# Attention stage: sums of squares on VectorE instead of GpSimd, and normalising on ScalarE instead of VectorE

### Which function is being tuned?

```python
def feature_map(x):
    return jnp.exp(-jnp.square(x) * 0.5)

def attention(x, Wq, bq, Wk, bk, Wv, bv, Wo, bo):      # 16 heads of 16
    q = feature_map(x @ Wq + bq)
    k = feature_map(x @ Wk + bk)
    v = x @ Wv + bv
    coeff = jnp.sum(q * k, axis=-1, keepdims=True)      # per head
    return (coeff * v) @ Wo + bo

x = x + 0.5 * ffn(layernorm(x), ...)                    # 8 experts, top 1, capacity 641
x = x + attention(layernorm(x), ...)
x = x + 0.5 * ffn(layernorm(x), ...)                    # same weights
```

### Which lines change?

The normalised tile is (x - mean) * rstd. Before, VectorE computed it in four instructions for each chunk. Now VectorE computes -mean * rstd for the four tiles in one small instruction, and ScalarE computes x * rstd + shift in four activations. The two additions q² + k² of each chunk go from GpSimd to VectorE, at two places in its order. The expert stages are as they were.

```diff
+        shift = sb("shift", [P, TC])
...
 GpSimd
-            def pair(c, m):
-                pool.wait_ge(a_ev, 6 * c + 2 * m + 2)
-                g_.tensor_tensor(sqq[:, m, :], sqq[:, m, :], sqk[:, m, :], ALU.add).then_inc(a_pair, 1)
             for s in range(-2, C + 4):
                 if 0 <= s + 1 < C:
                     add_bo(s + 1)
-                if 0 <= s < C:
-                    pair(s, 0)
-                if 0 <= s < C:
-                    pair(s, 1)
                 if 0 <= s + 2 < C:
                     rstd(a_ve, a_rs, s + 2, s + 2)
...
 ScalarE
+                def z_norm(c):
+                    act.wait_ge(a_nm, c + 1)
+                    after(act, a_t, KD * c)
+                    for i in range(TC):
+                        t = TC * c + i
+                        q = s_.activation(za[:, i, :], xe[:, t, 0:D], ACT.Identity, bias=shift[:, i:i + 1],
+                                          scale=xe[:, t, RSTD:RSTD + 1])
+                    q.then_inc(a_z, 1)
...
-                for s in range(-1, C + 3):
+                for s in range(-2, C + 3):
...
                         values(s)
                         head_exp(s, 1)
+                    if 0 <= s + 2 < C:
+                        z_norm(s + 2)
...
 VectorE
-            def ln_norm(c, n, rs, z, zdone):
-                dve.wait_ge(rs, n + 1)
-                for i in range(TC):
-                    t = TC * c + i
-                    q = v_.tensor_scalar(z[:, i, :], xe[:, t, 0:D], xe[:, t, MEAN:MEAN + 1],
-                                         xe[:, t, RSTD:RSTD + 1], ALU.subtract, ALU.mult)
-                q.then_inc(zdone, 1)
+            def z_shift(c):
+                dve.wait_ge(a_rs, c + 1)
+                after(dve, a_z, c)
+                ts = slice(TC * c, TC * c + TC)
+                v_.scalar_tensor_tensor(out=shift[:], in0=xe[:, ts, MEAN], scalar=-1.0, in1=xe[:, ts, RSTD],
+                                        op0=ALU.mult, op1=ALU.mult).then_inc(a_nm, 1)
+
+            def pair(c, m):
+                dve.wait_ge(a_ev, 6 * c + 2 * m + 2)
+                v_.tensor_tensor(sqq[:, m, :], sqq[:, m, :], sqk[:, m, :], ALU.add).then_inc(a_pair, 1)
...
                     if prev:
                         o_lo(s - 1, 1)
+                    if now:
+                        pair(s, 0)
                     if new:
                         for i in range(TC):
                             tile_moments(s + 2, s + 2, a_st, a_ag, 1, i)
...
                         z_lo(s + 1)
                     if now:
                         e_lo(s, 0)
+                        pair(s, 1)
                     if far and s - 3 < C - 1:
                         add_rows(n)
...
                         if new and h == 0:
-                            after(dve, a_t, KD * (s + 2))
-                            ln_norm(s + 2, s + 2, a_rs, za, a_z)
+                            z_shift(s + 2)
```

More of the change, by code:

```diff
@@ L210, in macaron @@
         rt_at, rt_row, rt_acc = sem("rt_at"), sem("rt_row"), sem("rt_acc")
+        a_nm = sem("a_nm")
         a_t, a_zh, a_zl, a_bo = sem("a_t"), sem("a_zh"), sem("a_zl"), sem("a_bo")
```

### What did one profiled run look like?

The page is one execution under the profiler, slowest core; times in us unless marked ns, Lnnn a source line. Parts: engine busy times, 40 slices in busy tenths (PEclk is TensorE's granted clock), DMA queues, the critical chain, the costliest instruction groups (busy, mean ns, idle before and its releaser), DMA issues.

```text
span 742.5 us, 14995 instructions
## 1 busy us (share of the span) xinstructions
PE 657.2 (89%) x4651; PEld 621.8 (84%) x4652; DVE 478.7 (64%) x1287; ACT 398.7 (54%) x805; POOL 290.0 (39%) x262
## 2 busy tenths in 40 slices
PE   5993999999999997499898889765999999999993
PEld 5882999999999997387687777654999999999992
DVE  3675685686677665657976765542668666856841
ACT  2213766767668765166533454112857776756740
POOL 3114234445447423345323222015244666445322
PEclk9998899999999999599987988756999999999997
DMA  8325242443343342700110101124133335235000
GB/s 275 130 116 159 87 145 68 153 121 109 123 156 102 103 137 86 263 22 29 58 59 28 55 33 58 57 90 131 44 130 104 119 123 166 86 98 165 22 24 15
DMA packets 32954, 75.15 MB, mean 101 GB/s; under 512 B 8708, under 2 KB 23180, under 8 KB 28160
## 3 DMA queue, kind: packets, MB, share of 16 engines
q1 hardware_dynamic: 24192, 58.02, 23.6%
q0 software_dynamic: 8704, 16.41, 6.8%
HBM read 55.98 MB, written 23.31 MB: 107 GB/s over the span
## 4 chain that ended last, share of the span: by engine, by line
PE 77%; DVE 12%; DMA 5%; issue 4%; ACT 1%; POOL 0%; SPq 0%; DVEq 0%; POOLq 0%; ACTq 0%
PE bank L1000 22%; PE bank L1002 21%; PE bank L1001 21%; PE bank L1034 6%; PE bank L1005 4%; DVE stats L605 2%; DVE xe L933 1%; PE bank L1093 1%; DMA xg<-xe,row_idx 1%; DMA xe<-x 1%; DVE ranks L675 1%; DMA xe<-xg,row_idx 1%; DMA xg<-xe 1%; DVE arena L916 1%; DVE lo_part L920 1%
## 5 line engine op out<-in xcount | busy, mean ns | idle before, releaser
L452 ACT ACTIVATE xe<-bank,b1s 128x256 f32<-128x256 f32 (+1 forms) x256 | 126.8, 495 | 94.9 <-PE bank L1002 94.7
L762 DVE TENSOR_TENSOR lo_part<-xe,hi_part 128x256 fp32r<-128x256 f32 (+1 forms) x256 | 112.3, 453 | 100.7 <-ACT hi_part L458 100.4
L1000 PE MATMUL bank<-w2h,hi_part 128*128 128x256 f32 (+1 forms) x584 | 165.8, 284 | 0.2 <-DVE lo_part L762 0.2
L1001 PE MATMUL bank<-w2l,hi_part 128*128 128x256 f32 (+1 forms) x584 | 164.6, 282 | 0.0
L1002 PE MATMUL bank<-w2h,lo_part 128*128 128x256 f32 (+1 forms) x584 | 164.4, 281 | 0.0
L1000 PE MATMUL bank<-zth,w1h 128*128 128x256 f32 (+1 forms) x512 | 153.9, 301 | 2.7 <-DVE ztl L753 2.7
L1002 PE MATMUL bank<-zth,w1l 128*128 128x256 f32 (+1 forms) x512 | 153.1, 299 | 0.0
L1001 PE MATMUL bank<-ztl,w1h 128*128 128x256 f32 (+1 forms) x512 | 152.6, 298 | 0.0
L357 POOL DMA_INDIRECT xe<-xg,row_idx x96 | 116.1, 1210 | 52.4 <-issue 28.4
L458 ACT CAST hi_part<-xe 128x256 fp32r<-128x256 f32 (+1 forms) x256 | 110.3, 431 | 13.2 <-ACT xe L452 2.9
L1000 PEld LDWEIGHTS bank<-w2h,hi_part 128*128 128x128 f32 (+1 forms) x584 | 108.7, 186 | 1.4 <-issue 0.8
(11 more groups left out here) (126 smaller groups left out, 1100.7 us busy)
## 6 DMA issues: line engine op xcount, KB each, us to landing
raw<-w SPq DMA_DIRECT2D x32, 1024.0 KB, 5.3
xg<-xe SPq DMA_DIRECT2D x4, 1040.0 KB, 3.9
xg<-xe SPq DMA_DIRECT2D x8, 520.0 KB, 2.6
xe<-x SPq DMA_DIRECT2D x8, 512.0 KB, 9.0
xe<-xg SPq DMA_DIRECT2D x8, 512.0 KB, 7.1
out<-xe SPq DMA_DIRECT2D x8, 512.0 KB, 2.9
xe<-b SPq DMA_DIRECT2D x16, 128.0 KB, 3.4
xe<-xg,row_idx POOLq DMA_INDIRECT x96, 5.0
```

The lines of the kernel that those rows point to most:

```text
L452: s_.activation(h, bank[2 + i % 4][:, 0:c1 - c0], ACT.Gelu, bias=b1s[:, x.b, f:f + 1]).then_inc(e_g, 1)
L762: v_.tensor_tensor(hl[:, f, c0:c1], hbuf[:, i % NH, 0:c1 - c0], hh[:, f, c0:c1].bitcast(F32), ALU.subtract).then_inc(e_hl, 1)
L1000: t_.matmul(o, ah, bh, start=first, stop=False)
L1001: t_.matmul(o, ah, bl, start=False, stop=False)
```

### How long did it take before?

| | us |
|---|---|
| median of 3 runs | 742.62 |
| the profiled execution | 744.19 |
| its span | 742.5 |
| PE / DVE / ACT / POOL busy in 400 to 420 us | 18.55 / 16.18 / 9.49 / 7.70 |
| L410 POOL `pair`, 128x512, mean of one (370 to 485 us) | 1.301 |
| L629 DVE normalising, 128x256, mean of one (same stretch) | 0.405 |
| L567 ACT copy, 128x512 from SBUF, mean of one (same stretch) | 0.620 |
| L564 ACT exponential, 128x512 from SBUF, mean of one (same stretch) | 0.632 |
| L458 ACT copy, mostly 128x256 from SBUF, mean of one (page) | 0.431 |

### What was expected?

TensorE and VectorE were taken to limit each other in turn in the attention stage. VectorE's path +0.5, normalising off the chain -1.5 and the start +0.6 made -0.4 us; predicted 742.4 us, range 739.0 to 746.5 us.

### What happened to the run time?

The kernel now needs 0.57% more time.

| | before | after |
|---|---|---|
| median of 14 runs each, us | 743.67 (741.04 to 748.07) | 746.71 (742.60 to 749.97) |
| ratio, 95% interval | | 1.0057 (1.0037 to 1.0076) |
| the profiled execution, its span, us | 744.19, 742.5 | 746.33, 744.6 |
| busy DVE / ACT / POOL, us | 478.7 / 398.7 / 290.0 | 474.3 / 414.9 / 266.6 |
| granted clock of TensorE, mean | 0.926 | 0.934 |

The ratio makes 743.67 x 0.0057 = 4.2 us, with 2.8 to 5.7 us by its interval; the medians lie 3.0 us apart. VectorE has less to do than before, and the time is still longer.

A forecast was written before the change was run, and what follows sets the result against it.

The forecast's parts named there:

- The step that failed: Attention stage, VectorE's path to the routing-row update: as long as before within 0.1 us a chunk, at most +0.5 us.
- The rival that it named: Attention stage: VectorE, ScalarE and TensorE's logits wait on each other, 0.8 us each chunk, low clock, 749 us; slower: chance 0.25.
- The normalising off the chain at full clock: Before the second addition to the rows: up to 1.1 us may go, probably 0.6 in two or three chunks, -1.5 us.
- The start: Start of the stage, path bare: 1.39 us on VectorE becomes a small instruction, 1.7 us on ScalarE and a hand-over, +0.6 us.
- ScalarE's price: Normalising on half-idle ScalarE: about 4 x 0.43 us a chunk, done well before the transposes want the result.

### Why the prediction missed

- **The main cause.** The change forecast as a draw (742.4 us, 739.0 to 746.5) came out at 746.71 us against 743.67 us, ratio 1.0057 (1.0037 to 1.0076). About 1 us of the distance to the forecast is the kernel before, whose median was 742.62 us in three runs and 743.67 us in fourteen; that is no part of the loss. The cause of the loss is one wait in the step of the last chunk. VectorE adds q² + k², ScalarE takes the exponential and copies it, and VectorE waits 1.35 us for that; behind the wait stand a subtraction, the second addition, and only then the update of the routing rows that TensorE's router logits need. TensorE is idle 2.01 us there instead of 0.39 us. With that update moved ahead of the other two in this one step, all engines keeping their work, the kernel took 744.05 us, ratio 1.0005 (0.9985 to 1.0025). With the last chunk's two additions on GpSimd and the other fourteen on VectorE it took 742.70 us, ratio 0.9987 (0.9966 to 1.0007).
- **The step that failed.** The prediction said that VectorE's path from the last addition to the rows of one step to that update keeps its length, within 0.1 us a chunk over five chunks. Measured from start to start, it went from 13.58 to 13.47, 13.60 to 13.47 and 13.61 to 13.46 us in three of them: the sum was about right there, since two additions of 0.69 us came and, in the one looked at closely, the two subtractions beside GpSimd's additions fell from 1.06 and 1.64 to 0.67 and 0.68 us. In the last but one, where GpSimd had slowed only one subtraction (1.59 us), it went from 12.13 to 12.68 us, and in the last from 10.78 to 12.40 us, 1.62 us more: two additions at 0.60 us from start to start and the wait of 1.35 us came, and a wait of 0.94 us for TensorE went. The prediction took the sum of one ordinary step for all. It did so with the wait as well: before the logits TensorE waited 2.17, 1.48, 1.19, 0.73 and 0.39 us in the five chunks of the kernel before, and not 1.48 us in each. In an ordinary step the statistics and low parts of the next chunk lie between the addition and the use of its exponential and hide ScalarE's 1.3 us; the last chunk has no next one. And in that step of the kernel before the subtraction was not slowed (0.68 us) either, so there was nothing to give back.
- **The rival that it named.** The strongest way to the other side was this very mutual wait of VectorE and ScalarE, priced at 0.8 us in every chunk and 749 us. At its full size it is real in one chunk, the last (1.35 us of VectorE); in the last but one VectorE waits 0.15 us, and in the ordinary step looked at, from 385 to 392 us, it does not wait.
- **What a wait costs.** The wait grew by 1.62 us, and the step by 3.01 us in the profile; the 14 runs give 4.2 us (2.8 to 5.7), their medians 3.0 us. Behind the wait the logits took 2.27 instead of 1.92 us, and the first half of the projection could be added to the rows 2.86 instead of 1.81 us after them, with the granted clock at 0.50 (1.2 GHz) from 460 to 468 us; before it was 0.50 and 0.77 in the two halves. With the additions on VectorE and the normalising back there, the logits took 1.92 us behind the same wait of 2.01 us, and from the start of the last chunk's step to the last update of the routing rows it took 57.52 us, where the changed kernel took 60.64 us and the kernel before 57.46 us. With a wait longer by 2.81 us put into the kernel before, at the same place, the time rose by 6.6 us (4.1 to 9.1). With TensorE kept busy through the wait of the changed kernel, the clock stayed at 1.00 (2.4 GHz) from 456 to 468 us in the profile, that of the fastest of its twelve runs, and the ratio was 1.0030 (1.0004 to 1.0055). So a wait there costs more than its length by the runs; that the surplus is the clock fits most of the profiles and is not shown. The Trainium skill, page "TensorE: Matmul & The Clock Gate", section "What's actually happening", says that the clock follows how busy the array has lately been. The profiles of the changed kernel as it is (0.50 from 460 to 468 us) and with TensorE kept busy in the wait (1.00) agree.
- **The normalising off the chain at full clock, forecast -1.5 us.** It gave 0.08 us a step where the clock is high: the two additions to the rows stand 2.60 us apart instead of 2.68 us. The chain passed through the normalising, but TensorE's projection was all but as long, and the second addition now waits 1.05 to 1.06 us for it. A row on the chain is worth only the distance to what would end next.
- **The start, forecast +0.6 us.** The normalising did end later, 10.64 instead of 9.87 us behind the weight split, but the first product came 0.18 us earlier. Before, a small VectorE instruction of 0.17 us took 0.85 us beside GpSimd's addition of the output bias and held up the low parts; now it runs ahead of that.
- **The sum.** The terms make -0.4 us in all, which with the base of 742.62 us is 742.2 us; the prediction said 742.4 us.
- **ScalarE's price, forecast 1.7 us a chunk.** It is 2.07 us for four activations of 128x256. The Trainium skill, page "ScalarE: Activation LUTs", section "What ACT_TABLE_LOAD costs", charges a scale or a bias that is read from memory extra, 0.093 us each, on top of 0.186 us and 0.833 ns an element, and lets neighbours overlap by 0.093 us. An estimate by its figures is 4 x 0.585 - 3 x 0.093 = 2.06 us, and the trace agrees (2.07 us). It cost nothing: with the additions back on GpSimd and this in place the kernel took 741.77 us, ratio 0.9991 (0.9969 to 1.0012).
- **What stays open.** With the additions on VectorE but the normalising back there too, the wait was the same 2.01 us and the kernel took 744.88 us, ratio 1.0032 (1.0006 to 1.0059), less than the whole change but within overlapping intervals. Whether normalising on ScalarE adds to the loss when the additions are on VectorE is therefore open. How the 4.2 us divide between idle time and clock is known only from single profiles.

### What carries over to other kernels?

A sum for one ordinary step of a software pipeline doesn't hold for its last steps: there the next chunk's work that hides a hand-over is missing, so follow the in-order engine through the first and the last steps by themselves. When an engine gets work that another engine must answer, put what a third engine waits for ahead of the answer, if nothing forbids it. And price a wait of TensorE by more than its length (a wait longer by 2.81 us came with 4.1 us or more), and a row on the chain only by the distance to the next thing that would end.

### What did the runs show of the hardware?

- Beside a GpSimd addition of 128x512 from SBUF, VectorE's instruction with two inputs from SBUF takes 1.64 us instead of 0.69 us, and one of 128x32 takes 1.83 us instead of 0.18 us beside GpSimd's addition of 128x1024; the row statistics, with one input, take 1.40 us for four beside it and 1.41 us without. The Trainium skill, page "GPSIMD Engine Reference", section "8. Key points", names two inputs from SBUF as a case of this contention; the trace agrees (1.64 against 0.69 us).
- It goes the other way as well: four VectorE additions of 128x512 that ran beside GpSimd's took 3.81 us instead of about 4 x 0.69, and GpSimd's took 1.88 us instead of 1.3 us.
- In the profiles, TensorE's clock fell at or just behind the last chunk's logits in all three kernels that waited 2.01 us or more ahead of them, and in one of the five where the wait was 0.39 us or filled, that of the kernel before. The wait is no condition for it: in the profile with the additions back on GpSimd the clock fell behind the logits of the last but one chunk too, to 0.56 from 438 to 440 us, after a wait of 0.39 us.
